# Routed expert results scatter-added to rows in memory, instead of stored by slot, gathered and combined

**Profiler page.** One profiled execution on the slowest core, in us unless ns is written; L12 is line 12 of the kernel. 1 busy time (PEld: TensorE's weight loads), 2 busy tenths in 40 slices (PEclk: granted clock), 3 DMA queues, 4 the chain that ended last, 5 costly groups with the idle time before them and its releaser, 6 DMA issues.

```text
span 493.8 us, 10541 instructions
## 1 busy us (share of the span) xinstructions
PE 468.7 (95%) x3706; PEld 364.3 (74%) x3706; DVE 269.2 (55%) x605; ACT 263.1 (53%) x519; POOL 158.2 (32%) x250
## 2 busy tenths in 40 slices
PE   8999969989899999999999999999999999999892
PEld 6675746666566666678988989898989989876561
DVE  4976849987569997655333332333333332315654
ACT  2655324456448798775455455546464455545430
POOL 2350400388401787541121120211121120007772
PEclk9999989999999999999999999999999999999997
DMA  8924892064113696450111111111121111013454
GB/s 291 318 77 143 205 247 76 1 191 145 50 44 84 179 293 172 152 161 23 44 54 35 54 55 54 35 54 54 44 56 33 55 54 44 13 44 96 139 150 127
DMA packets 32560, 51.23 MB, mean 104 GB/s; under 512 B 4604, under 2 KB 16924, under 8 KB 32512
## 3 DMA queue, kind: packets, MB, share of 16 engines
q1 hardware_dynamic: 24768, 36.59, 23.4%
q0 software_dynamic: 7184, 13.56, 11.1%
q10 hardware_dynamic: 560, 0.41, 0.3%
HBM read 37.79 MB, written 10.66 MB: 98 GB/s over the span
## 4 chain that ended last, share of the span: by engine, by line
PE 67%; DVE 17%; DMA 5%; POOL 3%; ACT 3%; issue 3%; SPq 0%; POOLq 0%; DVEq 0%; ACTq 0%
PE ps L862 20%; PE ps L845 19%; PE ps L761 10%; PE ps L781 10%; DVE hs L1325 3%; PE ps L796 2%; ACT hs L1021 2%; DVE xres L1296 2%; DVE stats L1120 2%; DVE xres L1467 2%; DMA wr<-crow_d 2%; PE ps L626 1%; PE ps L643 1%; POOL rt L537 1%; DVE wr L1199 1%
## 5 line engine op out<-in xcount | busy, mean ns | idle before, releaser
L1325 DVE SCALAR_TENSOR_TENSOR hs<-ps,hs 128x512 f16<-128x512 f32 (+1 forms) x156 | 99.9, 641 | 187.4 <-ACT hs L1021 187.3
L1018 ACT ACTIVATE ps<-ps 128x512 f32<-128x512 f32 (+1 forms) x156 | 85.2, 546 | 103.3 <-PE ps L761 56.5
L845 PE MATMUL ps<-rt,wr 128*128 128x256 f16 (+1 forms) x1104 | 117.3, 257 | 1.7 <-DVE rt L1493 1.3
L1021 ACT ACTIVATE hs<-ps 128x512 f16<-128x512 f32 (+1 forms) x156 | 87.1, 559 | 55.3 <-PE ps L862 49.4
L862 PE MATMUL ps<-wr,hs 128*128 x936 | 116.6, 273 | 0.0
L845 PEld LDWEIGHTS ps<-rt,wr 128*128 x1104 | 94.7, 98 | 14.0 <-issue 4.2
L862 PEld LDWEIGHTS ps<-wr,hs 128*128 128x128 f16 x936 | 90.3, 98 | 10.1
L529 POOL DMA_INDIRECT rt<-yn_d,gidx x39 | 37.6, 965 | 159.9 <-PE ps L796 152.8
L517 POOL DMA_INDIRECT tok_d<-tok,place x32 | 36.9, 1153 | 39.1 <-DVE place L1424 29.7
L761 PE MATMUL ps<-xt,wr 128*128 128x512 f16 x192 | 46.4, 379 | 2.1 <-DVE xt L1319 1.9
L781 PE MATMUL ps<-ws,hs 128*128 128x256 f16 x384 | 46.4, 273 | 1.7 <-DVE xres L1467 1.3
(11 more groups left out here) (227 smaller groups left out, 429.8 us busy)
## 6 DMA issues: line engine op xcount, KB each, us to landing
stage<-in_W SPq DMA_DIRECT2D x48, 256.0 KB, 3.6
wr<-in_W SPq DMA_DIRECT2D x32, 256.0 KB, 3.9
yslot_d<-stage SPq DMA_DIRECT2D x16, 256.0 KB, 2.1
xres<-in_x SPq DMA_DIRECT2D x4, 512.0 KB, 8.3
wr<-in_ctxT SPq DMA_DIRECT2D x4, 512.0 KB, 8.9
xres<-wr POOLq DMA_DIRECT2D x4, 512.0 KB, 12.1
yn_d<-wr POOLq DMA_DIRECT2D x4, 512.0 KB, 4.6
out_y<-xres SPq DMA_DIRECT2D x3, 512.0 KB, 3.5
```

The costliest lines, as they stand in the source:

```text
L845: last = mm(ps[:, n % RH, f * cols:(f + 1) * cols], wtile(w, a, k, (FU * g + f) * P, P), xst[:, j % RR, c, k, 0:cols], start=(m == 0), sto ...
L1018: act.activation(ps[:, n % RH, 0:cols], ps[:, n % RH, 0:cols], ACT.Gelu, scale=1.0 / (SC * SC)).then_inc(s.g_ready, 1)
L1021: act.activation(hs[:, n % RH, 0, 0:cols], ps[:, n % RH, 0:cols], ACT.Copy, scale=SC).then_inc(s.hi_done, 1)
L1325: v.scalar_tensor_tensor(out=hs[:, n % RH, 1, 0:cols], in0=ps[:, n % RH, 0:cols], scalar=SC, in1=hs[:, n % RH, 0, 0:cols], op0=ALU.mult, o ...
```

**Old kernel.**

- Time, median of 3 (lowest, highest): 494.96 us (494.83, 498.47)
- The profiled execution: its own time, its span: 495.58 us, 493.8 us
- TensorE matmuls busy: 468.7 us, 95%
- VectorE, ScalarE, GpSimd busy: 269.2, 263.1, 158.2 us
- `DMA_INDIRECT` of GpSimd, L529 (gathers for tiles): 39, 965 ns each
- `DMA_INDIRECT` of GpSimd, L517 (list of tokens): 32, 1153 ns each
- `DMA_INDIRECT` of GpSimd, L537 (gathers for combinations): 32, 974 ns each
- VectorE L1467 on 128x256 (`combine`): 32, 481 ns each
- DMA queues: all that was moved: 51.23 MB, mean 104 GB/s

**Computes.**

```python
def _L0_ffn_ref(x, centroids, routing_bias, Wfc_r, Wproj_r, Wfc_sh, Wproj_sh):
    raw = jnp.einsum('bsd,ed->bse', x, centroids)
    routing_scores = jax.nn.sigmoid(raw)
    balanced = jax.nn.sigmoid(raw + routing_bias)
    _, top_idx = jax.lax.top_k(balanced, TOP_K)
    gathered = jnp.take_along_axis(routing_scores, top_idx, axis=-1)
    top_w = jax.nn.softmax(gathered, axis=-1)
    ...
    h_sh = jax.nn.gelu(jnp.einsum('bsd,nfd->bsnf', x, Wfc_sh), approximate=False)
    shared_out = jnp.einsum('bsnf,ndf->bsd', h_sh, Wproj_sh)
    h_r = jax.nn.gelu(jnp.einsum('bsd,efd->bsef', x, Wfc_r), approximate=False)
    expert_out = jnp.einsum('bsef,edf->bsed', h_r, Wproj_r)
    routed_out = jnp.einsum('bsed,bse->bsd', expert_out, combine)
    return x + shared_out + routed_out
...
x = x + jnp.tanh(g_ffn[0]) * _L0_ffn_ref(_layernorm(x, axis=-1), ...)
```

**Modification.** The list of tokens per slot (`tok_d`, `gidx`) becomes a list of pairs (`rec_d`, `rec_s`): the token and its weight, so a slot's weight lies in the partition of the slot. Slots without a token point to a row behind the last token, which is zero in `yn_d`, and which nobody reads in `acc_d`. ScalarE multiplies by the weight as it takes a result out of its bank, 128 slots at a time. GpSimd then adds these rows to rows of `acc_d` by an indirect transfer, a tile's transfers waiting for those of the tile before. `acc_d` starts as a copy of `xres` (residual and units A), stored block by block between the loads of the weights and behind them. After the last tile blocks 0 and 1 are read back to `xres` for units C, and blocks 2 and 3 go from `acc_d` straight to the output. `yslot_d`, its gathers and the combinations are gone. In the last unit the first half of the addition waits for half of the matmuls only. The weights are worked out in unit 14 instead of 21.

```diff
+ACC_AT = (40, 56, 74)
...
-COMBINES = [0] + [2] * 14 + [4]
...
         @block.sync
+            def leave(b):
+                sp.wait_ge(s.acc_done, CR + added(max(m for m in LAST if m < UNITS_A and UNITS[m][1] == b)))
+                sp.dma_start(rows_of(acc_d, b), xres[:, b * TB:(b + 1) * TB, :]).then_inc(accin[b], 16)
             for p in range(FRONT, PIECES_ALL):
...
+                if p in ACC_AT:
+                    leave(ACC_AT.index(p))
                 piece(p)
-            def store(i, j):
-                sp.wait_ge(s.yr_taken, i * RR + j + 1 + CR)
-                w = width(j)
-                rows_ = yslot_d[bass.ds(i * (RR * w) + row_of(j), w), :]
-                sp.dma_start(rows_.rearrange("(h p) d -> p h d", p=P), ysb[:, j % RR, 0:w // P]).then_inc(ysout[j % RR], 16)
+            leave(B - 1)
+            for q, so in enumerate(ysout):
+                sp.wait_ge(so, gathered(max(range(q, TILES, RR))))
+            for b in range(2):
+                sp.dma_start(xres[:, b * TB:(b + 1) * TB, :], rows_of(acc_d, b)).then_inc(backin[b], 16)
+            sp.dma_start(A["out"][2 * L:T, :], acc_d[2 * L:T, :]).then_inc(s.out_done, 16)
-            out(2 * TB, 3 * TB, combined(2 * TB - 1))
-            out(3 * TB, 4 * TB, combined(4 * TB - 1))
-            out(0, TB, combined(6 * TB - 1))
+            out(0, TB, end - 2)
             out(TB, TB + 2, end - 1)
             out(TB + 2, 2 * TB, end)
...
         @block.gpsimd
+            pool.wait_ge(s.share_ready, 2)
...
-                    pool.indirect_dma_start(tok_d, ..., tok[:, n:n + 1], None).then_inc(s.tok_out, 16)
+                    pool.indirect_dma_start(rec_d, ..., rec[:, n, k, :], None).then_inc(s.tok_out, 16)
...
-            for c in range(2 * NT):
-                if c >= 8:
-                    pool.wait_ge(s.acc_done, CR + combined(c - 8))
-                pool.indirect_dma_start(gat[:, c % 8], None, yslot_d, ...).then_inc(gin[c % 8], 16)
+            def gather(j):
+                if j >= RR:
+                    pool.wait_ge(s.t_done, j - RR + 1)
+                for h in range(width(j) // P):
+                    pool.indirect_dma_start(xs[:, j % RR, h, :], None, yn_d, slot_rows(j, h)).then_inc(xsin[j % RR], 16)
+            def scatter(j):
+                pool.wait_ge(s.yr_taken, CR + evacuated(j))
+                if j:
+                    pool.wait_ge(ysout[(j - 1) % RR], gathered(j - 1))
+                for h in range(width(j) // P):
+                    pool.indirect_dma_start(acc_d, slot_rows(j, h), ysb[:, j % RR, h, :], None, compute_op=ALU.add).then_inc(ysout[j % RR], 16)
+            for j in range(2 * RR):
+                gather(j)
+            for b in range(B):
+                pool.wait_ge(accin[b], 16)
+            for j in range(TILES):
+                if j + 2 * RR < TILES:
+                    gather(j + 2 * RR)
+                scatter(j)
...
         @block.tensor, down(m)
+                    if t == 1 and m == UNITS_A + UNITS_C - 1:
+                        last.then_inc(s.half_done, 1)
...
         @block.scalar, yevac(i, j)
-                act.activation(ysb[:, j % RR].rearrange("p h d -> p (h d)")[:, 0:w], ps[:, 4 + j % RR, 0:w], ACT.Copy,
-                               scale=1.0 / (SC * SC)).then_inc(s.yr_taken, 1)
+                for h in range(width(j) // P):
+                    a = row_of(j) // P + h
+                    act.activation(ysb[:, j % RR, h, :], ps[:, 4 + j % RR, h * D:(h + 1) * D], ACT.Copy,
+                                   scale=rec_s[:, a, 1:2].bitcast(F32)).then_inc(s.yr_taken, 1)
...
         @block.vector, add_block(m)
+                elif b < 2:
+                    v.wait_ge(backin[b], 16)
                 for h in range(2):
+                    if h == 0 and m == UNITS_A + UNITS_C - 1:
+                        v.wait_ge(s.half_done, 1)
+                    else:
+                        v.wait_ge(s.p_done, CR + seq_of(m) + 1)
...
-                for c in combines(m):
-                    combine(c)
```

More of the change, by code:

```diff
@@ L76 @@
 assert len(PIECES) == UNITS_A and sum(PIECES) == PIECES_ALL - FRONT
-COMBINES = [0] + [2] * 14 + [4]
-assert len(COMBINES) == UNITS_C and sum(COMBINES) == 2 * NT
 def build_kernel(nc, A):
@@ L108, in build_kernel @@
         slots = sb("slots", [P, NT, 2], U32)
-        gidx = sb("gidx", [P, CHUNKS], U32)
-        tok = sb("tok", [P, NT], I32)
+        rec = sb("rec", [P, NT, 2, 2], I32)
+        rec_s = sb("rec_s", [P, CHUNKS, 2], I32)
         sums = sb("sums", [P, 16])
@@ L113, in build_kernel @@
         row_u = sb("row_u", [P, NT, 2], U32)
-        wt = sb("wt", [P, NT, 4])
+        wt = sb("wt", [P, NT])
         etab = sb("etab", [1, TILES], I32)
@@ L153, in build_kernel @@
         ws0 = wr[:, NE - 1, :, :]
+        nil = ws[:, 0, 0:2 * D].bitcast(F32)
         yn = r4[:, 0:2 * TB * D].rearrange("p (n d) -> p n d", d=D)
@@ L198, in build_kernel @@
         ysb = stage[:, :, :].rearrange("p a c -> p (a c)")[:, 0:RR * HT * D].rearrange("p (r h d) -> p r h d", r=RR, h=HT)
-        gat = rtf[:, 0:8 * D].rearrange("p (r d) -> p r d", r=8)
         ps = ctx.enter_context(nc.psum_tensor("ps", [P, 8, 512], F32))
@@ L204, in build_kernel @@
         crow_d = nc.dram_tensor("crow_d", [B, SKEW], F32).ap()
-        yn_d = nc.dram_tensor("yn_d", [T, D], F32).ap()
-        tok_d = nc.dram_tensor("tok_d", [SLOTS, 1], I32).ap()
-        yslot_d = nc.dram_tensor("yslot_d", [SLOTS, D], F32).ap()
+        yn_d = nc.dram_tensor("yn_d", [T + P, D], F32).ap()
+        rec_d = nc.dram_tensor("rec_d", [SLOTS, 2], I32).ap()
+        acc_d = nc.dram_tensor("acc_d", [T + P, D], F32).ap()
         names = ("x_in0 x_in1 x_in2 x_in3 w_in wq_in warm_ready xn_more w2_in b_in ctx_in0 ctx_in1 ctx_in2 ctx_in3 bvb_ready small_in const_ready prod_done wkq_ready zbias_done zbias_ready v1_done wvo_done ubias_done wvo_ready "
@@ L216, in build_kernel @@
                  "h_done g_ready hi_done hs_ready p_done cent_split "
-                 "xs_in0 xs_in1 t_done t_high t_taken yr_taken ys_out0 ys_out1 "
-                 "gather_in0 gather_in1 gather_in2 gather_in3 gather_in4 gather_in5 gather_in6 gather_in7 "
+                 "xs_in0 xs_in1 t_done t_high t_taken yr_taken ys_out0 ys_out1 nil_out half_done share_ready "
+                 "acc_in0 acc_in1 acc_in2 acc_in3 back_in0 back_in1 "
                  "out_done wt_ready acc_done")
@@ L232, in build_kernel @@
         ysout = [s.ys_out0, s.ys_out1]
-        gin = [s.gather_in0, s.gather_in1, s.gather_in2, s.gather_in3,
-               s.gather_in4, s.gather_in5, s.gather_in6, s.gather_in7]
+        accin = [s.acc_in0, s.acc_in1, s.acc_in2, s.acc_in3]
+        backin = [s.back_in0, s.back_in1]
         block = ctx.enter_context(nc.Block())
@@ L288, in lagged @@
             return bass.AP(a.tensor, a.offset + L - 1 - j, [a.ap[0], [-1, w]])
-        def combines(m):
-            done = sum(COMBINES[:m - UNITS_A])
-            return range(done, done + COMBINES[m - UNITS_A])
         def added(m):
[L297 to L307, removed]
+            return 2 * sum(q <= m for q in LAST)
         def routed_tiles(body):
@@ L325, in gathered, with evacuated, rows_of @@
             return sum(width(q) // P for q in range(j % RR, j + 1, RR)) * 16
+        def evacuated(j):
+            return sum(width(q) // P for q in range(j + 1))
+        def rows_of(a, b):
+            return a[b * L:(b + 1) * L, :].rearrange("(n p) d -> p n d", p=P)
         @block.sync
@@ L382, in _ @@
                     sp.wait_ge(s.circ_ready, 3 * B)
+                if p in ACC_AT:
+                    leave(ACC_AT.index(p))
                 piece(p)
-            def store(i, j):
-                sp.wait_ge(s.yr_taken, i * RR + j + 1 + CR)
-                w = width(j)
-                rows_ = yslot_d[bass.ds(i * (RR * w) + row_of(j), w), :]
-                sp.dma_start(rows_.rearrange("(h p) d -> p h d", p=P), ysb[:, j % RR, 0:w // P]).then_inc(ysout[j % RR], 16)
-            def sbody(i, j, follows):
-                store(i, j)
-            routed_tiles(sbody)
+            leave(B - 1)
[3 more added lines that the diff above has]
+                sp.dma_start(xres[:, b * TB:(b + 1) * TB, :], rows_of(acc_d, b)).then_inc(backin[b], 16)
+            o = A["out"].rearrange("(n p) d -> p n d", p=P)
+            sp.dma_start(A["out"][2 * L:T, :], acc_d[2 * L:T, :]).then_inc(s.out_done, 16)
             def out(n, to, done):
                 sp.wait_ge(s.acc_done, CR + done)
-                o = A["out"].rearrange("(n p) d -> p n d", p=P)
                 sp.dma_start(o[:, n:to, :], xres[:, n:to, :]).then_inc(s.out_done, 16)
             end = added(UNITS_A + UNITS_C - 1)
-            out(2 * TB, 3 * TB, combined(2 * TB - 1))
-            out(3 * TB, 4 * TB, combined(4 * TB - 1))
-            out(0, TB, combined(6 * TB - 1))
+            out(0, TB, end - 2)
             out(TB, TB + 2, end - 1)
             out(TB + 2, 2 * TB, end)
-            sp.wait_ge(s.out_done, 16 * (B + 1))
```

(66 more changed lines are left out.)

**Effect.** Faster: a run takes 1.1% less time than it did.

| | before | after |
|---|---|---|
| Time, median, run beside each other | 495.77 us | 489.73 us |
| Ratio of after to before | | 0.9885, 95% interval 0.9849 to 0.9922 |
| Span of the profiled execution | 493.8 us | 488.4 us |

The median of the kernel before was 494.96 us in the runs that the forecast started from; here, with one more run, it is 495.77. The change is worth 6.0 us, 1.15%, with an interval of 0.8 to 1.5%.

What follows compares the result with a forecast made beforehand. It took TensorE to set the routed stage's pace and VectorE's last add, then the last store, to set the old end. 494.96 − 5.4 + 0.4 = 490.0, with less contention 489.8 us; range 488.3 to 492.5 us.

Steps and rivals of the forecast that it cites:

- Scatters hide behind TensorE: Routed stage: five more indirect issues, 6.3 us, fit into TensorE's 27.7 us per three tiles, so they cost nothing.
- The rows read back are in time: Before units C: reading accumulated rows back starts near 450, is needed only near 466, and was given no time.
- The wait at the change of block: Units C: TensorE's wait behind two combinations and the block's first add goes away, −1.35 us.
- The last store stays the same: End of the kernel: the last add ends 5.4 us earlier, with the last store behind it unchanged.
- The half addition: Last unit: only the second half's add of 0.77 us stands behind the last matmul, ending near 484.0.
- The 0.4 us for weight loads and evacuation: Cost of 0.4 us added for three 512 KB stores between the weight loads and for the split evacuation.
- 5.4 forecast: End of units C: VectorE's last add moves from 489.43 to near 484.0, 5.4 us earlier.
- less contention: Whole kernel: a little less time if contention falls too, taking the estimate from 490.0 to 489.8 us.

**Why the prediction was right.**

The forecast was 489.8 us and the time is 489.73 us. Its mechanism holds in outline: the routed stage costs nothing more, and with gathers and combinations gone TensorE sets the end. But one of its steps failed, since the end of the kernel before lay on another path than it took, and two small terms missed. That the numbers agree to 0.1 us is luck: the errors cancelled.

**The main cause.** The kernel before ended when GpSimd was through. Its 32 gathers from the slots start only when the last tile is stored, take 1.27 us each with the 0.30 us between them, and end at 484.97. Behind them GpSimd's program ends with a `DRAIN`, and the span cannot end before it is over. The first and last gather, then the `DRAIN` of GpSimd and of SyncE (start; duration in ns) in the kernel before:

```profile
444.34 0.94 POOL L537 DMA_INDIRECT rt<-yslot_d,slots  x1 [38.40 <-DMA yslot_d<-stage]
...
484.02 0.95 POOL L537 DMA_INDIRECT rt<-yslot_d,slots  x1 [0.30 <-DVE xres L1467]
```

```profile
L84 POOLq DRAIN  x1: 11342/11342/11342, 482.3 to 482.3; - x1
L84 SPq DRAIN  x1: 7/7/7, 491.8 to 491.8; - x1
```

SyncE, which waits for the last store, was through at 491.8; GpSimd, whose `DRAIN` row begins while the last gathers are still running, at 482.3 + 11.34 = 493.6, and the span ends at 493.8. In the changed kernel the last scatter ends at 448.90, and the order is reversed:

```profile
L81 POOLq DRAIN  x1: 10965/10965/10965, 445.8 to 445.8; - x1
L81 SPq DRAIN  x1: 7/7/7, 488.2 to 488.2; - x1
```

GpSimd is through at 456.8, and what is left is TensorE, the last addition and the last store. Three kernels show the cause. Without gathers and combinations the kernel before took 489.46 us (beside 495.83). With the gathers kept and only the combinations left out it took 495.74 us (beside 496.19), although its last addition then came 4.5 us earlier in units C. (In both the routed results never reach the output.) And one memset of 0.20 us on GpSimd, put late into the changed kernel, took it from 489.73 to 493.48 us.

**Scatters hide behind TensorE: right.** The routed stage takes 215.57 us before and 215.55 us after. A scatter was priced at 1.25 us of GpSimd and 3 to 4 us to land; it takes 1.59 + 0.30 and 3.8 us. GpSimd still waits for results: 82.3 us in all.

**The rows read back are in time: right.** Issued at 451.12 and landed 4.2 us later; first used at 467.96.

**The wait at the change of block.** The forecast saw TensorE's wait fall from 1.35 us to nothing (it fell to 0.17), and took it off TensorE's end, which now sets the time. That is right for the kernel after. In the kernel before the wait cost nothing: with the block added ahead of the combinations the wait went and the time stayed (ratio 0.9994, 0.9966 to 1.0022), since GpSimd's gathers go on at their own rate.

**"The last store stays the same": the step that failed.** The forecast had the end of the kernel before on the path through VectorE, whose last addition ended at 489.43, and the last store; it took the 4.37 us from there to the end of the span as the store's, and kept them. With GpSimd done early the stretch is 2.54 us. The store itself did stay the same: the DMA engines fall silent about 1.7 us behind the last addition in both kernels, near 491.15 and 487.6. The difference of 1.8 us is how far GpSimd's end lay behind that path (493.6 against 491.8). The profile before had shown it: for about the last 2.6 us no DMA engine was busy, against 0.8 us after. The last window with DMA work, before and after (second column from the right: DMA share):

```profile
491.00:492.00 1.00, 0.00 (x0) 0.00 (x0) 0.00 (x0) 0.00 (x0) 0.00 (x0) 0.50 0.15 49
```

```profile
487.00:488.00 1.00, 0.00 (x0) 0.00 (x0) 0.00 (x0) 0.00 (x0) 0.00 (x0) 1.00 0.60 200
```

TensorE's clock, 0.50 in that stretch, had no part: kept at 1.00 by extra matmuls, it left the stretch at 4.42 us. With GpSimd out of the way but the old chain of additions kept, the kernel before would have ended near 489.43 + 2.54 = 492.0 us of its span (an estimate), so the rest of the gain did come from VectorE's earlier last addition, as the forecast said.

**The half addition: over-rated by 0.24 us.** It was to end 0.82 us behind the last matmul; it ends 1.06 us behind it. The first half started only at 484.25, and the second had to wait for it until 485.01. The half wait is worth 0.65 us (44.02 against 43.37 us).

**The 0.4 us for weight loads and evacuation: not found.** The routed stage, with the split evacuation in it, is as long as before. The changed kernel without the half wait, which has all three stores between the loads, came to its routed tiles at 225.33, the kernel before at 225.54, at a granted clock of 0.85 and 0.98 against 0.87 and 0.96 in the two stretches of 60 to 80 us. Since this start moves with the clock, a cost of 0.1 or 0.2 us is not ruled out.

**Why the errors cancel.** Within units C and behind, the change is worth 52.69 − 45.91 = 6.78 us in the profiles, against 5.4 forecast: 1.8 more for the end, and 0.5 less for the last addition (0.24 of it the half addition, 0.17 the wait that was left). The profiled execution after reached its routed tiles 1.40 us later than the one before, and TensorE's clock goes with it. Windows of 60 to 80 us, the kernel before first (third column from the right: granted clock):

```profile
60.00:70.00 10.00, 5.42 (x18) 3.41 (x17) 4.14 (x12) 2.67 (x5) 0.40 (x1) 0.87 1.14 220
70.00:80.00 10.00, 10.00 (x44) 7.60 (x43) 8.23 (x29) 3.30 (x6) 0.08 (x1) 0.96 0.63 154
```

```profile
60.00:70.00 10.00, 5.43 (x18) 3.40 (x17) 4.55 (x13) 2.67 (x5) 0.79 (x1) 0.78 1.15 216
70.00:80.00 10.00, 10.00 (x36) 7.22 (x36) 7.20 (x26) 2.65 (x5) 0.00 (x0) 0.88 0.65 163
```

TensorE idles 4.6 us there in both. The clock was back at full speed sooner in one than in the other, and this needs no change of the program: two executions of programs that are the same up to the last matmul began their routed tiles at 225.54 and 228.83. In medians the change is worth 6.0 us, 1.0 more than the forecast's net 5.0 (5.4 − 0.4). The forecast still hit, because the median that it started from, 494.96 us, lay 0.8 us below the 495.77 us beside the changed kernel, and because it took off another 0.2 us for less contention, which no run shows.

**What to carry to other kernels.**

Look at which engine's last work the end of the span follows, also when the chain of waits ends elsewhere: a stretch behind the last store in which no engine and no DMA is busy is a sign that something else is being waited for. The `DRAIN` at the end of each engine's program tells which engine was through last. By an estimate from these traces, GpSimd would have to be through 8.1 − 2.5 = 5.6 us ahead of the last addition to cost nothing in this kernel, and 8.8 − 2.5 = 6.3 us ahead behind a series of gathers; about the same amount of moving is free tile by tile behind TensorE, and is paid for in a queue at the end. A difference of 1 us between two profiles is to be looked for stage by stage, since the start alone moved by over 3 us from one execution to another.

**What the runs showed of the hardware.**

- **The program ended 8.1 to 8.9 us behind GpSimd's last instruction, when that was late.** It was 8.11 us behind a memset, 8.12 behind a plain transfer and 8.13 behind a gather, each put alone behind a wait of 35 us, and 8.83 to 8.90 us in four kernels behind a series of 32 gathers. Why the series has 0.7 us more stays open.
- **GpSimd's program ends with a `DRAIN` of several us.** In the kernel before without gathers and combinations it took 6.60 us, from 447.2, though GpSimd's last gather had ended at 408.84. In the changed kernel with one late memset it took 8.06 us, from 485.6. In the changed kernel it ended at 456.8, 7.9 us behind the last scatter, and cost nothing. SyncE's took 0.007 us. What GpSimd does during it the traces do not show.
- **The end of a GpSimd transfer's row is not the landing.** The Trainium skill, Perfetto Trace Analysis, DMA Instruction — SWDGE (GPSIMD), says that the profiler's end is when the descriptors are made, not when the data has moved. The trace agrees: a scatter's row is 1.59 us long, and it lands in 3.8 us.
- **An accumulating scatter of 128 KB landed in 3.8 us, a gather of the same size in 2.8 us**, and took 1.59 us of GpSimd against 1.00.
- **TensorE's clock came back after the same idle time of 4.6 us at different moments**: 0.87 and 0.96 of full speed in two stretches of 10 us in one execution, 0.78 and 0.88 in another, and 0.73 and 0.93 in a third whose program up to there is that of the first. The routed tiles began at 225.54, 226.94 and 226.03 us.
